# Layouts of the mode products in smaller pieces, a first spectrum stored by four pairs, and earlier loads of the weights

## The edit

Four things are edited. The mode product's layouts are made block by block (8 modes each), five blocks ahead of the block that is taken out, and the buffers and semaphores count blocks. The first spectrum writes four pairs into one of two large tiles, which lie where the pass keeps `hp` and `hh`, and stores them with four DMAs whose contiguous pieces are 1 KB instead of 256 B; the pairs' inputs lie alternately on partitions 0 to 5 and 64 to 69, and the next inputs are loaded when the matmul is done, ahead of the store. For this the order of the images in `a_d` and `m_d` becomes first images of all pairs, then second images, so the load of a pair of the inverse transform has rows of 2 KB in two places. The weight buffers `wst` are placed behind the pass's tiles, and the weights of the first two chunks of layers 1 to 3 are loaded near the end of the pass before. `HALVES` is 16 and `BLOCKS` 64.

```diff
@@ -272,6 +272,7 @@
             gt = place("gt", KY * P)
             hp = place("hp", PIX)
             hh = place("hh", PIX)
+            xm = [hp, hh]
             outer = region
             with ExitStack() as region:
                 xk = place("xk", PIX)
@@ -280,7 +281,6 @@
                 d1t = place("d1t", 2 * S * KY)
                 d2 = place("d2", 2 * KX * KY)
                 xs = [place(f"xs{i}", 2 * KX * KY) for i in range(AT_ONCE)]
-                xm = [place(f"xm{i}", 2 * KX * KY) for i in range(AT_ONCE)]
                 xg = place("xg", 3 * PIX // 2).rearrange("p (c s) -> p c s", c=3)
                 xjunk = [place(f"xjunk{i}", PIX // 2, BF16) for i in range(2)]
             with ExitStack() as region:
@@ -289,7 +289,6 @@
                 ot = place("ot", 512)
             region = outer
         with ExitStack() as region:
-            wst = [place(f"wst{i}", C * MODES) for i in range(2)]
             xst = [place(f"xst{i}", B * MODES) for i in range(2)]
             ws = [place(f"ws{i}", 4096) for i in range(2)]
             xs2 = [place(f"xs2{i}", 4096) for i in range(2)]
@@ -300,6 +299,7 @@
             mm0 = place("mm0", (KX // 2 - 1) * C)
             part_sums = place("part_sums", 2 * C)
             mode_sums = place("mode_sums", 4 * C)
+            wst = [place(f"wst{i}", C * MODES) for i in range(2)]
 
         ps = [ctx.enter_context(nc.psum_tensor(f"ps{i}", [P, SLOT], F32)) for i in range(4)]
 
@@ -365,17 +365,17 @@
 
             return mix_base(l)[g % 3] + (g % 3 == 0) + g // 3 + 1
 
-        def lay_x(tile, half):
-
-            return tile.rearrange("p (b m) -> p m b", m=MODES)[:, half * 32:(half + 1) * 32]
-
-        def laid_x(tile, h):
-
-            return tile.rearrange("p (m h b) -> p h m b", h=2, b=B)[:, h]
-
-        def lay_w(tile, half):
-
-            return tile.rearrange("p (o m) -> p m o", m=MODES)[:, half * 32:(half + 1) * 32]
+        def lay_x(tile, g):
+
+            return tile.rearrange("p (b m) -> p m b", m=MODES)[:, g % 8 * 8:(g % 8 + 1) * 8]
+
+        def laid_x(tile, h, g):
+
+            return tile.rearrange("p (m h b) -> p h m b", h=2, b=B)[:, h, g % 4 * 8:(g % 4 + 1) * 8]
+
+        def lay_w(tile, g):
+
+            return tile.rearrange("p (o m) -> p m o", m=MODES)[:, g % 8 * 8:(g % 8 + 1) * 8]
 
         def laid_w(tile, which):
 
@@ -488,9 +488,9 @@
                     sp.dma_start(tile[r, r], pw_t[layer]).then_inc(landed, 16)
 
             def load_m(j):
-                src = md.rearrange("y k r b m -> (y k r) b m")[:, bass.ds(2 * j, 2) if not isinstance(j, int)
-                                                               else slice(2 * j, 2 * j + 2), :]
-                sp.dma_start(mt.rearrange("p (i m) -> p i m", i=2), src).then_inc(m_in, 16)
+                src = md.rearrange("y k r (i j) m -> (y k r) j i m", i=2)[:, bass.ds(j, 1) if not isinstance(j, int)
+                                                                          else slice(j, j + 1)]
+                sp.dma_start(mt.rearrange("p (j i m) -> p j i m", j=1, i=2), src).then_inc(m_in, 16)
 
             def load_h(kind, j, k):
 
@@ -500,6 +500,9 @@
                         sp.dma_start(xk[row:row + 6, cols], x_p[j, :, cols]).then_inc(xk_in[k], 16)
                 else:
                     sp.dma_start(hp[:, cols], hd[j, :, cols]).then_inc(hp_in[k], 16)
+
+            def load_w(l, c):
+                sp.dma_start(wst[c % 2], w_modes[l, c]).then_inc(w_in[c % 2], 16)
 
             def run_pass(kind, q, base):
                 order_of = "middle" if kind == "second" else kind
@@ -561,7 +564,7 @@
                             for i in range(2):
                                 for b in range(2):
                                     src = d2[i * C:(i + 1) * C, b * 512:(b + 1) * 512]
-                                    dst = ad[:, b, :, 2 * (j - 2) + i, :].rearrange("k c m -> c k m")
+                                    dst = ad[:, b, :, PAIRS * i + j - 2, :].rearrange("k c m -> c k m")
                                     sp.dma_start(dst, src.rearrange("p (k m) -> p k m", k=CH))\
                                         .then_inc(a_out, 16)
                         if step == "sum":
@@ -588,34 +591,38 @@
                 iteration("body", PAIRS - 1, more=False)
                 iteration("tail", PAIRS)
                 if order_of == "middle":
+                    load_w(q, 0)
+                    load_w(q, 1)
                     iteration("end", PAIRS + 1)
 
             def run_first():
 
                 def load(n, k):
-                    sp.dma_start(xs[k][0:6, :], xa.rearrange("(j r) m -> j r m", r=6)[n]).then_inc(xs_in[k], 16)
-
-                def pair(n, k, i):
-
-                    sp.wait_ge(freed[k], FIRST_BASE[k] + i + 1)
-                    sp.sem_inc(apart, 1)
+                    row = k % 2 * C
+                    sp.dma_start(xs[k][row:row + 6, :], xa.rearrange("(j r) m -> j r m", r=6)[n]).then_inc(xs_in[k], 16)
+
+                def store(g):
+
+                    for k in range(AT_ONCE):
+                        sp.wait_ge(freed[k], FIRST_BASE[k] + g + 1)
                     for u in range(2):
                         for b in range(2):
-                            src = xm[k][u * C:(u + 1) * C, b * 512:(b + 1) * 512]
-                            dst = ad[:, b, :, 2 * n + u, :].rearrange("k c m -> c k m")
-                            sp.dma_start(dst, src.rearrange("p (k m) -> p k m", k=CH)).then_inc(xm_out[k], 16)
+                            src = xm[g % 2][u * C:(u + 1) * C, b * 2048:(b + 1) * 2048]
+                            at = PAIRS * u + AT_ONCE * g
+                            dst = ad[:, b, :, at:at + AT_ONCE, :].rearrange("k c b m -> c k (b m)")
+                            sp.dma_start(dst, src.rearrange("p (k m) -> p k m", k=CH)).then_inc(xm_out[g % 2], 16)
 
                 sp.wait_ge(xa_out, 16 * GROUPS)
                 for k in range(AT_ONCE):
                     load(k, k)
-                with sp.Fori(0, PAIRS // AT_ONCE - 1) as i:
-                    for k in range(AT_ONCE):
-                        pair(i * AT_ONCE + k, k, i)
-                        load((i + 1) * AT_ONCE + k, k)
-                for k in range(AT_ONCE):
-                    pair(PAIRS - AT_ONCE + k, k, PAIRS // AT_ONCE - 1)
-                for k in range(AT_ONCE):
-                    sp.wait_ge(xm_out[k], LEAD + 64 * PAIRS // AT_ONCE)
+                for g in range(PAIRS // AT_ONCE):
+                    if g + 1 < PAIRS // AT_ONCE:
+                        for k in range(AT_ONCE):
+                            sp.wait_ge(filled[k], FIRST_BASE[k] + g + 1)
+                            load((g + 1) * AT_ONCE + k, k)
+                    store(g)
+                for i in range(2):
+                    sp.wait_ge(xm_out[i], LEAD + 64 * PAIRS // AT_ONCE // 2)
                 sp.wait_ge(xg_summed, 10)
 
             def run_mix(l):
@@ -624,7 +631,8 @@
                     for row in range(2):
                         sp.dma_start(xst[par][row * C:(row + 1) * C, :],
                                      ad[c, row].rearrange("c b m -> c (b m)")).then_inc(x1_in[par], 16)
-                    sp.dma_start(wst[par], w_modes[l, c]).then_inc(w_in[par], 16)
+                    if l == 0 or c >= 2:
+                        load_w(l, c)
 
                 def store(c):
 
@@ -644,7 +652,7 @@
                     if c + 2 < CH:
 
                         for laid in (x0_laid, w_laid):
-                            sp.wait_ge(laid, l * HALVES + 2 * (c + 1))
+                            sp.wait_ge(laid, l * BLOCKS + 8 * (c + 1))
                         load(c + 2)
                     store(c)
 
@@ -883,9 +891,10 @@
                     for k in range(AT_ONCE):
                         pe.wait_ge(xs_in[k], 16 * (i + 1))
                         pe.wait_ge(freed[k], base[k] + i)
+                        r = slice(k % 2 * C, k % 2 * C + 6)
                         for n in range(2):
-                            mm = pe.matmul(ps[k][:, n * 512:(n + 1) * 512], fc0[0:6, :],
-                                           xs[k][0:6, n * 512:(n + 1) * 512], start=True, stop=True)
+                            mm = pe.matmul(ps[k][:, n * 512:(n + 1) * 512], fc0[r, :],
+                                           xs[k][r, n * 512:(n + 1) * 512], start=True, stop=True)
                         mm.then_inc(filled[k], 1)
                 last = PAIRS // AT_ONCE
                 pe.wait_ge(xg_summed, 10)
@@ -930,13 +939,13 @@
                     at = half % 2
                     if half < 2:
                         pe.wait_ge(pw_spread, 2 * l + half + 1)
-                    for laid in (x0_laid, w_laid):
-                        pe.wait_ge(laid, l * HALVES + half + 1)
                     x = xs2[at].rearrange("p (k m n) -> p k m n", k=4, m=8)
                     w = ws[at].rearrange("p (k m n) -> p k m n", k=4, m=8)
                     for k in range(4):
```

(86 more changed lines are left out.)

## What the kernel has to compute

```python
def _spectral_conv(h, w1, w2):
    xf = jnp.fft.rfft2(h)
    top = jnp.einsum('bixy,ioxy->boxy', xf[:, :, :M1, :M2], w1)
    bot = jnp.einsum('bixy,ioxy->boxy', xf[:, :, -M1:, :M2], w2)
    of = jnp.zeros(xf.shape, dtype=xf.dtype)
    of = of.at[:, :, :M1, :M2].set(top)
    of = of.at[:, :, -M1:, :M2].set(bot)
    return jnp.fft.irfft2(of, s=(h.shape[-2], h.shape[-1]))
h = jnp.einsum('bhwi,ic->bhwc', x, fc0_w) + fc0_b
h = h.transpose(0, 3, 1, 2)
for l in range(LAYERS):                      # LAYERS = 4, M1 = M2 = 16
    sc = _spectral_conv(h, w1r[l] + 1j * w1i[l], w2r[l] + 1j * w2i[l])
    pw = jnp.einsum('bihw,oi->bohw', h, pw_w[l]) + pw_b[l][None, :, None, None]
    y = sc + pw
    mean = y.mean(axis=(0, 2, 3), keepdims=True)
    var = y.var(axis=(0, 2, 3), keepdims=True)
    y = (y - mean) * jax.lax.rsqrt(var + EPS)
    y = y * gamma[l][None, :, None, None] + beta[l][None, :, None, None]
    h = jax.nn.gelu(y, approximate=False)
```

## The kernel as it stood

| what | value |
|---|---|
| time, median of 3 runs | 5241.04 us (5238.87 to 5241.41) |
| profiled execution, its own time | 5241.59 us |
| its span | 5239.7 us |
| TensorE matmul busy | 4657.1 us (89%) |
| TensorE weight loads busy | 3306.9 us (63%) |
| VectorE busy | 2254.5 us (43%) |
| ScalarE busy | 1971.6 us (38%) |
| chain of waits: TensorE, ScalarE, VectorE, DMA | 76%, 6%, 6%, 5% |

### One profiled run, no edit

The page is one execution under the profiler, slowest core; times in us unless marked ns, Lnnn a source line. Parts: engine busy times, 40 slices in busy tenths (PEclk is TensorE's granted clock), DMA queues, the critical chain, the costliest instruction groups (busy, mean ns, idle before and its releaser), DMA issues.

```text
span 5239.7 us, 128303 instructions
## 1 busy us (share of the span) xinstructions
PE 4657.1 (89%) x51573; PEld 3306.9 (63%) x51573; DVE 2254.5 (43%) x3081; ACT 1971.6 (38%) x2017; POOL 34.3 (1%) x44
## 2 busy tenths in 40 slices
PE   4777999999777999999687999999678999996877
PEld 2266777777655777777566777777565555554853
DVE  3065333333265444444365333333364233334647
ACT  0265232333264333333264333323364555554320
POOL 0000000000000000000000000000000000000100
PEclk7587899999888999999788999999788999998778
DMA  4674467666675778887784888888773333332420
GB/s 89 160 223 136 121 164 164 152 160 164 146 230 172 224 229 227 232 236 235 178 239 159 220 230 233 237 233 231 190 223 132 113 110 119 112 113 52 84 47 8
DMA packets 751611, 881.22 MB, mean 168 GB/s; under 512 B 391395, under 2 KB 592355, under 8 KB 742731
## 3 DMA queue, kind: packets, MB, share of 16 engines
q1 hardware_dynamic: 751499, 879.63, 61.5%
HBM read 428.67 MB, written 348.05 MB: 148 GB/s over the span
## 4 chain that ended last, share of the span: by engine, by line
PE 76%; ACT 6%; DVE 6%; DMA 5%; SPq 3%; issue 3%; POOL 0%; DVEq 0%; ACTq 0%; POOLq 0%
PE ps L736 12%; PE ps L804 11%; PE ps L798 7%; PE ps L837 7%; PE ps L819 7%; PE ps L825 7%; PE ps L942 6%; PE ps L774 5%; PE ps L844 4%; ACT ws L1569 3%; PE ps L792 3%; DMA wst<-w_modes 2%; PE ps L852 2%; PE ps L924 2%; SPq L606 2%
## 5 line engine op out<-in xcount | busy, mean ns | idle before, releaser
L1522 ACT ACTIVATE hh<-ps,mom 128x1024 f32<-128x1024 f32 x512 | 597.1, 1203 | 549.7 <-PE ps L804 541.2
L804 PEld LDWEIGHTS ps<-con,gt 64*128 64x128 f32 x8192 | 509.2, 191 | 417.6 <-issue 389.6
L1129 DVE COPY d<-ps 128x512 f32<-128x512 f32 x392 | 269.1, 687 | 1110.4 <-PE ps L825 924.5
L942 PEld LDWEIGHTS ps<-ws,xs 128*128 128x128 f32 x4096 | 545.9, 218 | 213.6 <-issue 213.6
L1505 ACT COPY d<-ps 128x1024 f32<-128x1024 f32 x98 | 185.9, 1897 | 1287.0 <-PE ps L837 1287.0
L942 PE MATMUL ps<-ws,xs 128*128 128x128 f32 x4096 | 569.5, 305 | 81.1 <-ACT ws L1569 81.1
L804 PE MATMUL ps<-con,gt 64*128 64x128 f32 x8192 | 608.9, 289 | 0.7 <-DVE gt L1142 0.7
L825 PEld LDWEIGHTS ps<-ht 128*64 128x64 f32 x12288 | 425.1, 138 | 221.7 <-issue 221.7
L837 PE MATMUL ps<-con,d1t 128*128 128x64 f32 x3136 | 387.3, 284 | 83.4 <-DMA d1t<-d 83.4
L837 PEld LDWEIGHTS ps<-con,d1t 128*128 128x128 f32 x3136 | 373.8, 199 | 91.9 <-issue 84.0
L825 PE MATMUL ps<-ht 128*64 128x64 f32 x12288 | 424.0, 222 | 0.0
(11 more groups left out here) (183 smaller groups left out, 4701.9 us busy)
## 6 DMA issues: line engine op xcount, KB each, us to landing
h_d<-hh SPq DMA_DIRECT2D x384, 512.0 KB, 6.2
hp<-h_d SPq DMA_DIRECT2D x384, 512.0 KB, 4.9
d1t<-d SPq DMA_DIRECT2D x1568, 64.0 KB
xst<-a_d SPq DMA_DIRECT2D x64, 1024.0 KB, 15.4
wst<-w_modes SPq DMA_DIRECT2D x32, 2048.0 KB, 20.4
m_d<-mo SPq DMA_DIRECT2D x64, 1024.0 KB, 5.8
mt<-m_d SPq DMA_DIRECT2D x128, 512.0 KB, 4.8
a_d<-d SPq DMA_DIRECT2D x384, 128.0 KB, 3.5
```

Source lines behind the costliest of these rows:

```text
L804: mm = pe.matmul(o[:, t * 512 + i * P:t * 512 + (i + 1) * P], gt[r, (4 * k + i) * P:(4 * k + i + 1) * P], ew_m[r, :], start=False, stop=(i ...
L942: mm = pe.matmul(ps[slot][:, m * P:(m + 1) * P], x[:, k, m], w[:, k, m], start=True, stop=True)
L1522: act.activation(hh[:, cols], o[:, :], ACT.Gelu, bias=shift_v, scale=scale_v).then_inc(freed[slot], 1)
```

## On the chip

New time over old: 0.9475, so faster.

The kernel after takes 4964.61 us (median of 3 runs, 4963.32 to 4973.44) against 5241.04 us: a ratio of 0.9475, 95% interval 0.9458 to 0.9493.

A forecast was written before the change was run, and what follows sets the result against it. It took TensorE at a low clock to bound the first spectrum and ScalarE's layout to hold up the mode product, no engine being full. Savings of 20, 128, 36 and 3 us sum to 187, giving 5055 us, range 4975 to 5140.

The forecast's parts named there:

- the steady mode product: Mode products after their start: a block falls from 3.45 to 2.95 us, saving 128 us over four layers.
- the first spectrum: First stage: about a quarter of TensorE's work hidden, 25 us, less some 5 us for the larger last store: 20 us.
- the passes: Passes before the mode products: the weight preload queues ahead of the last spectrum's store, a microsecond or two.
- the starts of the layers: Free arena to TensorE's first block: about 12 us saved in each of layers 1 to 3, 36 together; layer 0 gains 3.
- low edge: Low end of the range for the whole kernel: 4975 us if TensorE's clock rises with its density.
- ScalarE's layout of four blocks: Steady mode product: this 4.72 us layout holds ScalarE and with it the products that free PSUM; pieces remove the hold.
- the added fixed costs: Mode product layouts in pieces: three fixed costs more per instruction and half-spectrum, small against the slack of both engines.
- the second chunk of weights: Start of layers 1 to 3: TensorE also loses its wait for this chunk, within about 12 us saved each.
- The way to be slower: Passes: the inverse's 2 KB input rows and early weights crowd DMA; 128 loads 3.5 us late cost 450, ending near 5500.
- The high edge of the range: High end of the range for the whole kernel: 5140 us if the mode product's blocks stay near 3.2 us.

## Looking back

### Why the prediction was wrong in size

The direction and the place were right: forecast 5055 us (4975 to 5140), measured 4964.61. The step that failed is the size of one term, that for the steady mode product. It fell short by 96 us; the first spectrum gave 10 us more than forecast, the passes 3 more and the starts of the layers 18 less, together the 90 us beyond the forecast.

**The steady mode product, forecast 2.95 us a block of 8 modes and 128 us saved; measured 2.58 and 224. This is the main cause of the outcome:** with the layouts cut into pieces of one block and everything else as before, the kernel took 4996.8 us, 243 of the 276 us gained. The forecast saw that no engine was full and that the idle time of TensorE, 0.68 us of 3.45 a block, would mostly go; this part was right, 136 us measured. It left the 2.77 us a block that TensorE was busy at a clock of 0.85 as they were, and its sum put the effect of the gaps on the clock at nothing. But the gaps kept the granted clock, between its levels of 1.2 and 2.4 GHz, at a mean of 0.85 of full speed; when they went it was 0.98, and the same matmuls took 2.43 us, 87 us less in 256 blocks. A run shows the direction of cause: with unused matmuls put into TensorE's gaps, and the long layouts kept, the clock of the stage rose to 0.96 and the kernel became 92 us faster. The prediction had named the rising clock, but only as the condition of its low edge. TensorE: Matmul & The Clock Gate of the Trainium skill says in Part 1 (What's actually happening) that the throttled state is the default and activity releases it; these runs agree (0.85 with gaps, 0.96 to 0.99 with the gaps filled or gone).

**What held the blocks up, forecast: ScalarE's layout of four blocks, 4.72 us; measured: VectorE's three, 6.77 us in a row.** ScalarE had its square ready a microsecond sooner, and the products began the moment VectorE's own layouts were over. With the pieces issued four in a row on ScalarE alone the kernel took 5005.1 us; with the same on VectorE alone 5273.9 us, above even the 5241 of before. The trace of before had it: in 200 us TensorE waited 41.5 us, all for VectorE's products. The forecast did not need the right engine for its sum, but took the longest single instruction for the longest hold. It also called the added fixed costs small against the slack: they were for ScalarE, but VectorE went from 63% busy to 95%. The page Perfetto Trace Analysis of the Trainium skill, in Optimizing Scalar/DVE Operations, puts both sides: "If Scalar/Vector aren't saturated, but are causing bubbles on other engines, breaking up instructions may allow work to be completed sooner", and grouping helps where they are saturated. The runs agree: VectorE was busy 125.78 of 200 us, the nine added instructions cost 0.81 us for four blocks (7.58 against 6.77), and breaking up gained when products went between the pieces, and lost when they did not.

**The start of the layers, from the free arena to TensorE's first block, forecast 36 us less for layers 1 to 3 and 3 for layer 0; measured 20.5 for all four, of which the early weights bring nothing that can be told.** The kernel after with the weights loaded late took 4975.9 us, its interval over that of the kernel after; its waits and steady stretches sum to 739.2 us against 738.7. The forecast had TensorE begin when the images are there. They land 12.8 us after the arena is free, as before (12.6), but TensorE begins 3.1 us later still, behind VectorE's first layouts: 6.1 us gained in layer 1 instead of 9.7. The forecast added some 2 us for the second chunk of weights, for which ScalarE had waited 2.8 us in layer 1; that wait is gone, but VectorE sets the pace there. TensorE begins 3.4 us sooner with early weights than with late ones, runs three blocks and waits 3 us for VectorE's first product. What lasts at the starts comes from the shorter first layouts: with these alone the waits fell from 88.7 to 77.3 us.

**The first spectrum, forecast 20 us; measured 29.7 up to the first free arena, for another reason than the one given.** About 5 us of it lie ahead of the first matmul and also appear in a kernel whose first spectrum is that of before, so they are not the change's; the stage itself fell from 129.1 to 104.4 us, 24.7. The forecast let only the last matmul of a pair overlap the first of the next and called that a quarter of TensorE's 115.80 us, 25 us (a quarter is 29). In fact two pairs on two row tiles ran side by side whole, 7.37 us for four pairs instead of about 15. Nor were the stores without a limit, as the forecast had read from a DMA share of 0.60: with TensorE twice as fast the stage became bound by the sync engine, which issues the loads and stores of a group of four pairs in 11.95 us. Two errors nearly cancelled, so that the term is near the forecast by luck. TensorE: Matmul & The Clock Gate of the Trainium skill, in Part 3 (Packing small matmuls — row/col tiling), has matmuls on different row tiles run at the same time in one array; the trace agrees, pairs end in twos.

**The passes, forecast unchanged but for a small delay; measured 4014.1 us against 4016.9.** The way to be slower that the forecast named, the inputs of the inverse transform 3.5 us late each, did not come: TensorE waited for them 22.5 us in all after and 19.6 before, and they landed 5.2 us after their issue against 4.8. Over all traces of this study the passes took 3994 to 4017 us with the code of before and 4014 to 4037 with that of the kernel after. But the two lowest belong to the fastest execution of their kernels, and the higher ones to the slowest or only one, so whether the new code costs the passes a few us stays open.

The high edge of the range was not what its own condition gives: blocks of 3.2 us save 0.25 x 256 = 64 us, with the other terms 5118 us and not 5140.

### What to carry to other kernels

Where TensorE's granted clock is low in a stage with gaps, take its busy time at full clock, not as measured, as the floor of what is left when the gaps go; here that was 87 us of 224. To find who makes the gaps, read the idle time of the engine that nearly bounds the stage and what ended it: here 41.5 us of 200, all ended by VectorE. A hold is the whole row of instructions between two releases, not the longest one: look for the instruction that starts with no idle time right behind its engine's other work. Splitting such work pays only if the releasing instruction goes between the pieces, and a load moved ahead pays only if nothing else arrives later: here the images and VectorE did.

### What the hardware showed that I had not expected

Extra matmuls whose output nobody reads made a kernel 92 us faster, 5150.3 against 5242.7 us, because the granted clock rose from 0.85 to 0.96 in the stage.

Pairs of matmul groups issued one after the other, four pieces each, on partitions 0 to 5 and 64 to 69, ran together from start to end rather than only where they met: 1.84 us a pair instead of 3.8, at a clock of 0.50.
